# Transposed products by transposing the node products, ge multiplied in at the split, and another order of stages

### Which function is being tuned?

```python
# x: (128, 64, 128), adj: (128, 64, 64)
def _mlp(x, W1, b1, g, beta, W2, b2):
    h = x @ W1 + b1
    mu = jnp.mean(h, axis=-1, keepdims=True)
    var = jnp.var(h, axis=-1, keepdims=True)
    h = (h - mu) * jax.lax.rsqrt(var + LN_EPS) * g + beta
    h = jax.nn.gelu(h, approximate=False)
    return h @ W2 + b2
ei = jnp.broadcast_to(slots[:, :, None, :], (b, n, n, d))
ej = jnp.broadcast_to(slots[:, None, :, :], (b, n, n, d))
edge_feat = jnp.concatenate([ei, ej], axis=-1)
edge_out = _mlp(edge_feat, We1, be1, ge, bge, We2, be2)
w = adjacency * (1.0 - jnp.eye(n))
messages = jnp.einsum('bij,bijd->bid', w, edge_out)
delta = _mlp(jnp.concatenate([slots, messages], axis=-1), Wn1, bn1, gn, bgn, Wn2, bn2)
return slots + delta
```

### What was edited?

The second product, with features on the partitions, is replaced by four transposes of the node products that ScalarE has copied out. For that the node products are now formed without ge; GpSimd multiplies ge in ahead of the split. ScalarE undoes the node order of the node products when it copies the transposes. As the transposes need the node products, these come first (run 1 of TensorE), the transposes at run 4, the squares at the end of GpSimd's iteration, and the variances in run 0 of the next iteration, now one quad ahead and not two. VectorE makes the variance after unit 2 and the first guess after unit 3.

```diff
             def split(k):
                 pool.wait_ge(ab_done, k.count())
                 ...
-                nc.gpsimd.tensor_copy(ab_hl[:, :, :, 0], ab[:]).then_inc(hi_done, 1)
+                nc.gpsimd.tensor_tensor(ab_s[:], ab[:], ge_s[:].unsqueeze(1).to_broadcast([128, 2, 2, D]),
+                                        ALU.mult).then_inc(ab_scaled, 1)
+                pool.wait_ge(ab_scaled, k.count())
+                nc.gpsimd.tensor_copy(ab_hl[:, :, :, 0], ab_s[:]).then_inc(hi_done, 1)
                 pool.wait_ge(hi_done, k.count())
-                nc.gpsimd.tensor_tensor(ab_hl[:, :, :, 1], ab[:], ab_hl[:, :, :, 0].bitcast(F32),
+                nc.gpsimd.tensor_tensor(ab_hl[:, :, :, 1], ab_s[:], ab_hl[:, :, :, 0].bitcast(F32),
                                         ALU.subtract).then_inc(lo_done, 1)
 # SyncE, iteration k
                 if (k + 1).exists():
+                    load_g(k + 1, 0)
                     store_std(k + 1)
+                    load_s(k + 1, 0)
                     store_rT(k + 1)
                     load_r(k + 1)
-                    load_g(k + 1, 0)
-                    load_s(k + 1, 0)
 # GpSimd, iteration k (after newton, deviations, select_weights of k + 1)
                     node_bias(k - 1)
+                    residual(k - 1)
+                if (k + 2).exists():
+                    split(k + 2)
+                if (k - 1).exists():
+                    normalise(k - 1)
                 if (k + 2).exists():
                     squares(k + 2)
-                if (k - 1).exists():
-                    residual(k - 1)
-                    normalise(k - 1)
-                if (k + 2).exists():
-                    split(k + 2)
 # ScalarE, iteration k, after unit u
                     if u == 3 and (k + 2).exists():
-                        copy_abT(k + 2)
-                    if u == 5:
-                        if (k + 1).exists():
-                            act.wait_ge(rT_full, (k + 1).count())
-                        if (k - 1).exists():
-                            copy_mT(k - 1)
-                        if (k + 1).exists():
-                            copy_rT(k + 1)
+                        copy_ab(k + 2, p[:])
+                    if u == 5 and (k - 1).exists():
+                        copy_mT(k - 1)
+                    if u == 9 and (k + 1).exists():
+                        copy_rT(k + 1)
                     if u == 11 and (k + 2).exists():
-                        copy_ab(k + 2, p[:])
+                        copy_abT(k + 2)
 # VectorE, iteration k, after unit u
-                    if u == 1 and (k - 2).exists():
-                        finish(k - 2)
-                    if u == 10:
-                        if (k + 2).exists():
-                            dve.wait_ge(v_full, (k + 2).count())
-                        if (k - 1).exists():
-                            node_sum(k - 1)
-                        if (k + 2).exists():
-                            variance(k + 2)
-                        if (k - 1).exists():
-                            node_stats(k - 1)
-                    if u == 11:
-                        if (k - 1).exists():
-                            dve.wait_ge(stats_done, (k - 1).count())
-                            node_mean(k - 1)
-                        if (k + 2).exists():
-                            first_guess(k + 2)
+                    if u == 2:
+                        if (k + 1).exists():
+                            dve.wait_ge(v_full, (k + 1).count())
+                        if (k - 2).exists():
+                            finish(k - 2)
+                        if (k + 1).exists():
+                            variance(k + 1)
+                    if u == 3 and (k + 1).exists():
+                        first_guess(k + 1)
+                    if u == 9:
+                        if (k + 1).exists():
+                            dve.wait_ge(rT_full, (k + 1).count())
+                        if (k - 1).exists():
+                            node_sum(k - 1)
+                    if u == 10 and (k - 1).exists():
+                        node_stats(k - 1)
+                    if u == 11 and (k - 1).exists():
+                        dve.wait_ge(stats_done, (k - 1).count())
+                        node_mean(k - 1)
 # TensorE
+            def transpose_products(k):
+                pe.wait_ge(ab_done, k.count())
+                for m in range(2):
+                    for a in range(2):
+                        last = nc.tensor.transpose(p[:, 256 * m + 128 * a:256 * m + 128 * a + 128], ab[:, a, m], ident)
+                last.then_inc(abT_full, 1)
 # TensorE, iteration k
                     if run == 0:
                         ...
+                        if nxt:
+                            variances(k + 1, p[:, 256:384])
                     if run == 1 and two:
                         ...
-                        feature_products(k + 2)
+                        pe.wait_ge(ve_done, (k + 1).count())
+                        node_products(k + 2, p)
                     if run == 2:
                         ...
-                        if nxt:
-                            transpose_r(k + 1, p[:, 256:384])
                     if run == 3:
                         ...
-                        if two:
-                            variances(k + 2, p[:, 256:384])
+                        if nxt:
+                            transpose_r(k + 1, p[:, 256:384])
                     if run == 4 and two:
                         if prev.exists():
                             pe.wait_ge(h_read, prev.count())
-                        pe.wait_ge(ve_done, (k + 2).count())
-                        node_products(k + 2, p)
+                        pe.wait_ge(rT_done, (k + 1).count())
+                        transpose_products(k + 2)
                     if run == 5 and prev.exists():
                         if two:
-                            pe.wait_ge(ab_done, (k + 2).count())
+                            pe.wait_ge(abT_done, (k + 2).count())
+                        elif nxt:
+                            pe.wait_ge(rT_done, (k + 1).count())
                         transpose_n1(prev)
```

More of the change, by code:

```diff
@@ L129, in build @@
         w1c = sb("w1c", [128, 2, D])
-        w_ab = sb("w_ab", [128, 2, D])
+        ge_s = sb("ge_s", [128, 2, D])
         w_h = sb("w_h", [128, D])
@@ L146, in build @@
         ab = sb("ab", [128, 2, 2, D])
+        ab_s = sb("ab_s", [128, 2, 2, D])
         ab_hl = sb("ab_hl", [128, 2, 2, 2, D], F32R)
@@ L201, in build @@
         ab_full, ab_done, hi_done, lo_done = sem("ab_full"), sem("ab_done"), sem("hi_done"), sem("lo_done")
+        ab_scaled = sem("ab_scaled")
         v_full, ve_done, y_done = sem("v_full"), sem("ve_done"), sem("y_done")
@@ L453, in copy_abT @@
                     act.wait_ge(sq_done, (k - 1).count())
-                nc.scalar.activation(abT[:, 0], p[:, 0:256], ACT.Identity, bias=be1c_col[:])
-                nc.scalar.copy(abT[:, 1], p[:, 256:512]).then_inc(abT_done, 1)
+                left, right = p[:, 0:256], p[:, 256:512]
+                if k.c >= 2:
+                    left = left.rearrange("q (a r p) -> q a p r", a=2, r=16)
+                    right = right.rearrange("q (a j h) -> q a h j", a=2, h=2)
+                    dst = (abT[:, 0].rearrange("q (a p r) -> q a p r", a=2, p=8),
+                           abT[:, 1].rearrange("q (a h j) -> q a h j", a=2, h=2))
+                else:
+                    dst = abT[:, 0], abT[:, 1]
+                nc.scalar.activation(dst[0], left, ACT.Identity, bias=be1c_col[:])
+                nc.scalar.copy(dst[1], right).then_inc(abT_done, 1)
             def copy_ab(k, src):
@@ L460, in copy_ab @@
                     act.wait_ge(lo_done, (k - 1).count())
+                    act.wait_ge(abT_full, (k - 1).count())
                 nc.scalar.copy(ab[:].rearrange("q a m f -> q (a m f)"), src).then_inc(ab_done, 1)
@@ L464, in copy_rT @@
                 act.wait_ge(rT_full, k.count())
+                if (k - 2).exists():
+                    act.wait_ge(h_read, (k - 2).count())
                 if (k - 1).exists():
@@ L628, in _ @@
             link(nc.vector.tensor_scalar(w1c[:, 1], w1v[:, 1], mean[:, 1:2], 1.0 / 64, ALU.subtract, ALU.mult))
[L629 to L632, removed]
+            nc.vector.tensor_scalar(ge_s[:, 0], ge_r, 1 / R_SCALE, None, ALU.mult)
+            nc.vector.tensor_scalar(ge_s[:, 1], ge_r, 64 / R_SCALE, None, ALU.mult).then_inc(centred, 1)
             nc.vector.tensor_scalar(bge_s[:], bge_r, 1 / R_SCALE ** 2, None, ALU.mult)
@@ L660, in _ @@
             first_newton()
-            variance(Quad(1))
-            first_guess(Quad(1))
             dve.wait_ge(w2_loaded, 16)
@@ L676, in iteration @@
                     if u == 0 and k.c == 0:
+                        dve.wait_ge(v_full, 2)
                         dve.wait_ge(fold_full, 1)
@@ L708, in node_products @@
             def node_products(k, dst):
```

(46 more changed lines are left out.)

### Where does the old version spend its time?

How to read it: one execution, slowest core, us unless ns; L and a number is a source line. 1 busy time by engine, 2 the same in 40 slices (tenths; PEclk the granted TensorE clock), 3 DMA queues, 4 the chain that set the end, 5 groups by cost and what they waited for, 6 DMA issues and landing times.

```text
span 736.7 us, 25703 instructions
## 1 busy us (share of the span) xinstructions
PE 695.7 (94%) x10916; PEld 558.5 (76%) x10916; DVE 658.8 (89%) x811; ACT 611.1 (83%) x774; POOL 471.3 (64%) x832
## 2 busy tenths in 40 slices
PE   4499999999999999999999999999999999999995
PEld 3377777778777778787777877778777777787773
DVE  5689999999999999999999999999899989999994
ACT  4488888888888888888888888888888888888893
POOL 4836677666667766667766666776656776666612
PEclk9699999999999999999999999999999999999998
DMA  5857777776766876677777676687667587766630
GB/s 179 183 135 153 153 166 169 173 172 149 159 153 153 184 173 158 141 160 162 167 177 168 153 157 150 159 181 175 155 143 166 133 187 174 169 148 138 148 71 15
DMA packets 176306, 114.39 MB, mean 155 GB/s; under 512 B 54848, under 2 KB 165440, under 8 KB 176192
## 3 DMA queue, kind: packets, MB, share of 16 engines
q1 hardware_dynamic: 176192, 112.75, 67.8%
HBM read 81.27 MB, written 31.46 MB: 153 GB/s over the span
## 4 chain that ended last, share of the span: by engine, by line
PE 76%; DVE 17%; issue 4%; DMA 2%; ACT 1%; POOL 0%; SPq 0%; POOLq 0%
PE up L742 29%; PE msg L762 29%; DVE z L618 14%; PE p L723 3%; PE p L705 2%; PE p L706 2%; PE p L778 2%; PE p L779 2%; PE p L712 2%; PE p L710 2%; DVE outs L608 1%; PE p L771 1%; PE p L785 1%; DMA select<-in_pattern 1%; DMA lsta<-store_s 0%
## 5 line engine op out<-in xcount | busy, mean ns | idle before, releaser
L618 DVE TENSOR_TENSOR z<-up,rwa 128x1024 f32<-128x1024 f32 x512 | 599.1, 1218 | 55.3 <-PE up L742 55.3
L493 ACT ACTIVATE g<-z 128x1024 f32<-128x1024 f32 x512 | 539.9, 1062 | 101.9 <-DVE z L618 87.5
L742 PE MATMUL up<-gmov,lsta 114*128 114x512 f32 x1024 | 302.1, 421 | 21.6 <-DVE z L618 13.0
L762 PE MATMUL msg<-g,wsel 128*32 128x129 f32 x8192 | 267.1, 276 | 1.4 <-ACT ms L475 0.7
L742 PEld LDWEIGHTS up<-gmov,lsta 114*128 114x128 f32 x1024 | 182.7, 196 | 96.7 <-issue 41.2
L762 PEld LDWEIGHTS msg<-g,wsel 128*32 128x32 f32 x8192 | 214.0, 110 | 35.6 <-issue 22.2
L401 POOL TENSOR_TENSOR vpe<-mv,eps 128x2 f32<-128x2 f32 x32 | 6.3, 197 | 182.1 <-DVE mv L601 182.1
L345 POOL TENSOR_TENSOR nt<-nt,ve 128x128 f32<-128x128 f32 x93 | 43.0, 462 | 7.3
L329 POOL TENSOR_TENSOR ab_hl<-ab,ab_hl 128x512 fp32r<-128x512 f32 x32 | 41.5, 1297 | 2.6
L346 POOL TENSOR_TENSOR nt<-newton_c,nt 128x128 f32<-128x128 f32 x93 | 37.3, 401 | 7.3
L344 POOL TENSOR_TENSOR nt<-y 128x128 f32<-128x128 f32 x93 | 37.5, 403 | 4.9
(11 more groups left out here) (107 smaller groups left out, 677.0 us busy)
## 6 DMA issues: line engine op xcount, KB each, us to landing
gmov<-store_ab SPq DMA_DIRECT2D x64, 512.0 KB, 5.4
xin<-in_xw SPq DMA_DIRECT2D x32, 576.0 KB, 7.0
store_ab<-ab_hl SPq DMA_DIRECT2D x32, 512.0 KB, 3.8
gmov<-store_ab SPq DMA_DIRECT2D x64, 256.0 KB, 5.8
store_s<-s_hl SPq DMA_DIRECT2D x32, 256.0 KB, 2.6
lsta<-store_s SPq DMA_DIRECT2D x128, 64.0 KB
out_x<-outs SPq DMA_DIRECT2D x32, 128.0 KB, 4.5
store_r<-rT SPq DMA_DIRECT2D x32, 64.0 KB, 1.8
```

The lines of the kernel that those rows point to most:

```text
L493: nc.scalar.activation(g[:, slot, :, 0:D], z[:, slot], ACT.Gelu).then_inc(g_done, 1)
L618: nc.vector.tensor_tensor(z[:, u % Z_RING], up[k.unit(u) % U_RING][:], rv.unsqueeze(2).to_broadcast([128, TILES, D]), ALU.mult).then_inc(z ...
L742: last = nc.tensor.matmul(up[n % U_RING][:, 4 * par:4 * par + 4, :].rearrange("q t f -> q (t f)"), selector[:, h], gmov[pair][0:K_ROWS, 2 ...
L762: last = nc.tensor.matmul(msg[32 * c:32 * c + 32, 0:D + 1], ws[:, at0:at0 + 32], g[:, u % Z_RING, tile, 0:D + 1], start=(u % 8 == 0 and tl ...
```

### What were the times without the change?

| what | value |
|---|---|
| profiled execution: its own time, its span | 738.96 us, 736.7 us |
| busy: PE, PEld, DVE, ACT, POOL | 94%, 76%, 89%, 83%, 64% |
| granted TensorE clock, mean | 0.985 of full speed |
| chain that ended last | PE 76%, DVE 17%, issue 4%, DMA 2%, ACT 1% |
| DVE L618 (scale), x512 | 599.1 us busy, 55.3 us idle before it, for PE |
| DVE L608 (finish), L559 (variance), L565 (first guess), mean | 416, 282, 197 ns |
| one quad, POOL L401 at 395.35 to POOL L401 at 417.06 | 21.7 us |
| two transposes, PE L771 at 408.59 to PE L729 at 408.81 | 0.22 us |
| POOL L386, L389 (node bias), L395 (residual), one | 0.62, 0.74, 0.74 us |
| POOL L327, L329 (split), mean | 616, 1297 ns |
| POOL L401, L403, L407 (normalise), one | 0.20, 0.70, 0.62 us |
| POOL L401 | 182.1 us idle before its 32, for DVE L601 |

### What happened to the run time?

The kernel now needs 17.9% more time.

The changed kernel took 872.88 us (median of 4 runs, 863.24 to 873.57), the kernel before 738.0 us beside it: a ratio of 1.1795, with a 95% interval of 1.171 to 1.188. That is 135 us more, outside the forecast range of 795 to 845 us.

A forecast was written before the change was run, and what follows sets the result against it. The bound was a ring from VectorE's late guess through GpSimd to TensorE's normalised nodes: 6.4 + 16.4 = 22.8, + 1.8 + 0.2 = 24.8 us a quad, 3.1 more; 29 x 3.1 = 90, 737.6 + 90 = 828 us, range 795 to 845.

The forecast's parts named there:

- TensorE sets the pace before.: Kernel before the change: one quad takes 21.7 us, with TensorE busy 94% of the span and VectorE 89%.
- By this alone 30 quads lose 0.44 us each, 13 us in all.: On TensorE, two feature products (about 0.88 us) give way to four transposes (0.44 us), saving 13 us in all.
- A ring through GpSimd: GpSimd's Newton steps now wait for VectorE's guess after unit 3; normalised nodes come late, making the quad 24.8 us.
- the guess at 6.4 us: On VectorE, the first guess is ready 6.4 us after the start of the quad's first products.
- GpSimd's 9.3 us to the node bias: On GpSimd, 9.3 us pass from the guess until the node bias.
- its four terms: On GpSimd after the guess: 9.3 us to the node bias, 2.1 bias and residual, 3.2 split with multiplication, 1.7 normalise.
- TensorE used to transpose them at about 19.9: TensorE transposed the normalised nodes about 19.9 us into the quad; now they come at 22.8, so it waits.
- the forecast ring: From VectorE's guess through GpSimd's Newton steps, bias, split and normalise to TensorE's transposes and next products: 24.8 us a quad.
- the 24.8 that I had forecast: Length of a changed quad: 22.8 + 1.8 + 0.2 us for semaphores, 3.1 us more than before.
- TensorE's 1.8 us behind the wait: On TensorE, the next quad's first products follow the transposes of the normalised nodes 1.8 us later.
- Some 29 quads pay it: 29 x 3.1 = 90 us.: Over the whole kernel, some 29 quads each grow by 3.1 us, adding 90 us to 737.6 us.
- The store and load ... end before that wait does.: Stores and loads of standard deviations and r start later, but end before TensorE's wait for the normalised nodes.

### Why the direction was right and the size wrong

The main cause of the 135 us is the new order of stages, not the new arithmetic. The variances of the next quad are made one quad ahead and not two, so VectorE's first guess comes 6.1 us into a quad, where before it lay ready when the quad began. GpSimd's Newton steps and all that stands behind them are late with it: GpSimd makes the node bias 10.8 us after the guess, VectorE waits for it, and VectorE's next guess comes late in turn. Such a closed chain of waits is a ring. Three kernels show it. Two keep the transposes and the multiplication: with the guess alone 3.9 us earlier the time was 810.2 us, and with the store of the standard deviations on SyncE's queue moved ahead of the load of the products as well it was 741.5 us, against 738.75 before and 872.9 as changed. The third keeps the new order but has the old arithmetic, and took 907.3 us.

- **"TensorE sets the pace before."** Right by the rows: in a quad of 21.71 us TensorE was busy 21.34 and VectorE 20.04, and VectorE waited 55.3 us in all for TensorE's edge sums, TensorE 13.0 us for VectorE's scale operations.
- **"By this alone 30 quads lose 0.44 us each, 13 us in all."** Mis-sized, and not seen in the time. With the late guess out of the way, the kernel with four transposes took 741.5 us and the same kernel with the second products (and without the multiplication) 740.1 us. From the start of the transposes to the next weighted sums it took 0.67 us, with the products 0.96: 0.29 us less and not 0.44, as the forecast had left out the change to what follows. TensorE's stages behind them took 0.2 us longer, and the quad became 0.1 us shorter. Why these stages are longer isn't shown, nor what the multiplication takes of the saving. In the changed kernel's late order the arithmetic did help, by 34 us (907.3 to 872.9), and there the products stood in the ring and ran at half clock, 0.85 us apart and not 0.44.
- **"A ring through GpSimd", from VectorE's guess on.** Right, and its terms were well sized: the guess at 6.4 us was 6.1, GpSimd's 9.3 us to the node bias were 9.35, the multiplication priced at 1.30 took 1.27, and the normalised nodes came 16.3 us after the first Newton step, forecast as 16.4 (its four terms make 16.3).
- **"TensorE used to transpose them at about 19.9": the normalised nodes as the wait that closes the ring.** This is the step that failed. The ring closed earlier. The node bias is made behind the same Newton steps, 10.8 us after the guess, at about 17.0 us of the quad; VectorE asks for it after unit 9, at 13.8, and it waited 3.3 us in each of 30 quads, 99.5 us in all. I had priced the bias as a term on the way to normalise and never asked who else waits for it. With VectorE held up, TensorE asked for the normalised nodes 1.2 us or more after they were done. With the bias alone put ahead of the Newton steps the time fell to 821.1 us, and there the forecast ring did bind: TensorE waited for the normalised nodes in 30 quads. One such quad took 24.6 us (mean 24.1) against the 24.8 that I had forecast, by luck of two errors: GpSimd's part was 1.4 us shorter, since the bias was out of it, and TensorE's 1.5 us longer, for the clock.
- **TensorE's clock wasn't in the sum.** The forecast took TensorE's 1.8 us behind the wait from a row at full clock. A wait of 3.2 us leaves TensorE empty, and after it the granted clock fell to 0.50; means of 0.93 and 0.87 over quads of 25.6 and 27.2 us make 3.6 and 7.1 us at that half. VectorE's waits for TensorE ahead of its scale operations rose from 55.3 to 89.9 us. So a quad took 25.5 to 27.2 us, 26.0 in the mean, and not 24.8. By an estimate, 0.7 us of these 1.2 are the clock: from the node sum to the same place ten units on VectorE needed 14.7 us in the mean, and 14.0 in the kernel of 741.5 us, which ran at a clock of 1.00. The other 0.5 us are the ring through the bias, longer than the one forecast. The Trainium skill (TensorE: Matmul & The Clock Gate, Part 1 on the HAM clock gate) says that the gate gives full or half rate by how busy the engine has been of late. This trace agrees: 1.00 or 0.50 in 2 us windows, with values between only in windows in which it changed.
- **"Some 29 quads pay it: 29 x 3.1 = 90 us."** Each of 28 quads paid 4.2 us, 119 us in all, and the start and the end of the kernel another 16 us, for which the sum had no term.
- **"The store and load ... end before that wait does."** True in the changed kernel, where VectorE waited for r once. But it was the next bound close behind. With bias and normalise both moved up the time was 797.5 us, a quad 23.4 us in the mean, and VectorE waited 92.1 us for r.
- **The range.** It held one ring with one length. Three rings began at the late guess, with quads of 26.0, 24.1 and 23.4 us in the mean, each measured with those before it taken away. Taking away the first gave 52 us, the second 24 us; the early guess with the one store moved ahead gave 132.

Left open: the store moved ahead with the late guess kept wasn't tried, so how the 132 us divide between the two isn't shown. The early guess alone gave 63 us. In the changed kernel this store was issued as soon as its data were ready and took 3.4 us against 2.6 before, so the place of this one store can have cost little there before the guess was early. Open too is what carries the 5 us that the multiplication costs in the old order (744.3 us).

### What carries over to other kernels?

When a stage is made later, list everybody who waits for anything behind it, with the moment at which each asks, and take the first that comes up short. Expect the next ring close behind it, and a load or store queue served in program order is one of the waiters. A wait that empties TensorE cost its length here and then some microseconds at half clock. And price a replaced stage from its start to the start of the stage behind it, in both kernels: 0.44 us a quad, priced from the operations alone, was 0.29 so measured, and 0.1 in the length of the quad.

### What did the runs show of the hardware?

- In the changed kernel TensorE sat idle 3.2 to 3.5 us in the quads shown; behind the idle time that ended at 259.95 the granted clock was 0.50 from 261 to 265 us, and 48 weighted sums took 2.0 to 2.8 us where they take 1.53 at 1.00. How much of the half clock falls on a quad changes from one to the next: 27.2, 25.6, 25.8 us, with a long one first every third and later every fifth quad.
- With the node bias moved up, TensorE sat idle 2.0 us for the normalised nodes (to 417.92), after six microseconds at 1.00 in which it was busy 1.9 to 2.0 of every 2 us. Behind it the granted clock was 0.50 from 418 to 420 us, and 48 weighted sums took 2.79 us.
- A store of 256 KB took 3.4 us from its issue until the next step when the last load had been issued 2.8 us ahead, and 5.6 us when loads of 512 and 256 KB had been issued 1.4 and 0.7 us ahead of it on the same queue. The medians from issue to landing over all 32 stores are 3.4 and 5.4 us, and 2.7 us with the store issued ahead of these loads. The Trainium skill (DMA: Bandwidth & Descriptors, section Queues, rings and completion order) says that each DMA engine takes the descriptors of a ring in their order. The longer time behind the loads agrees with that; whether it comes from the order or from shared bandwidth no run here tells apart.
